# A three-pass graph kernel: node degrees counted by digits, count matrices kept as bytes, and 19 blocks with 28 gathered groups in place of 17 with 36

### What is the reference?

```
h = relu(layernorm(x))
s1[n]  = sum of h[src] over the edges with dst = n        ; cnt[n] = number of such edges
h1     = relu((s1 @ W1.T) / max(cnt,1) + b1 where cnt>0)
x      = x + (segment_sum(h1[src]) @ W2.T) / max(cnt,1) + b2 where cnt>0
h      = relu(layernorm(x))
m      = relu([h[src], emb[type]] @ msg_W.T + msg_b)      ; agg = segment_sum(m) / max(cnt,1)
out    = x + layernorm(h + agg @ upd_W.T + upd_b) * g + b
```

### What does the change do?

1. `NB` becomes (19, 19, 15): 19 blocks and 28 gathered groups in the first and second pass. Sorting, too, runs over 19 blocks.
2. `near_tab` holds bytes. In `near_of` a third instruction of ScalarE copies the unit's bf16 matrices to one of two byte buffers in the space of the former `cnt`; SP stores those. `load_near` loads bytes, with six buffers (`RING`) in place of four; `widen` reads bytes.
3. Counting by digits of the node number, not of the place in the window. `make_digits`, once, at unit 3 of block 0, splits all destinations into a low digit of 4 bits and a high digit relative to that of the block or group. `make_digit_hot(b)` makes the one-hots (18 columns) of the block before and, for blocks 1 to 10, of up to three gathered groups; `count_digits` multiplies them to 16x18 counts, `add_counts` adds each to `count2` (16 rows by low digit, 408 columns by high digit). After the pass 8 products with `take_low` turn `count2` into the column of degrees. `halve_hot`, `half_count`, `digits_of`, `make_spread`, `block_count`, the adds to `cnt`, its memset and the DMA over `count_rows` go.
4. After the first pass the bias is no product: VectorE makes product x 1/count + b1 (`rows_biased`), ScalarE takes relu of it with the scale `has`, and GpSimd makes the rest of the rounding (`row_rest`), inside `clear_sums`, in place of VectorE.

```diff
-    NB = (B + 4, B + 4, B + 2)
+    NB = (B + 6, B + 6, B + 2)
...
-    NEAR_SLOTS, RING, WIDES = 3, 4, 3
+    NEAR_SLOTS, RING, WIDES = 3, 6, 3
...
-        near_tab = nc.dram_tensor("near_tab", (NB[0], P, BUCKETS, WIN_B), bf16, kind="Internal").ap()
+        near_tab = nc.dram_tensor("near_tab", (NB[0], P, BUCKETS, WIN_B), u8, kind="Internal").ap()
...
+            def row_rest(v):
+                pool.wait_ge(first_part, v + 1)
+                nc.gpsimd.tensor_tensor(htab2[:, in_unit(v), 1, :], h_u[v], htab2[:, in_unit(v), 0, :].bitcast(fp32), ALU.subtract)\
+                    .then_inc(rest_made, 1)
...
-                        for h in range(2):
-                            pool.wait_ge(h_ready[h], 2 * STEPS)
-                        nc.gpsimd.memset(cnt, 0.0).then_inc(sums_cleared, 1)
...
-                            last = nc.scalar.activation(h_u[v][:, j, :], post_ps[v % 4][:, j, :], ACT.Relu,
-                                                        scale=rinv[:, t:t + 1])
+                            last = nc.scalar.activation(h_u[v][:, j, :], h_u[v][:, j, :], ACT.Relu, scale=has[:, t:t + 1])
...
-                    act.wait_ge(near_stored[slot], 16 * (n // NEAR_SLOTS))
...
+                act.wait_ge(near_made, 2 * n + 2)
+                if n >= 2:
+                    act.wait_ge(near_stored[n % 2], 16 * (n // 2))
+                nc.scalar.activation(near_bytes[n % 2][:, 0:m * WIN_B], near[slot][:, 0:m, :].rearrange("p j f -> p (j f)"), ACT.Copy)\
+                    .then_inc(bytes_made, 1)
...
+            def count_digits(b):
+
+                pe.wait_ge(digit_hot_ready, b)
+                pe.wait_ge(counted, COUNTS_BEFORE[b])
+                pe.wait_ge(code_T_ready, min(b + 1, STORED))
+                at = 0
+                for k, groups in enumerate(COUNTS[b]):
+                    for g in groups:
+                        for c in range(C):
+                            last = mm(digits_ps[k], digit_hot[:, at + c, 0:DIGIT], digit_hot[:, at + C + c, :],
+                                      (g, c) == (groups[0], 0), (g, c) == (groups[-1], C - 1))
+                        at += 2 * C
                 last.then_inc(digits_done, 1)
...
+            def make_digits(k):
+
+                if k == 0:
+                    for h in range(2):
+                        dve.wait_ge(h_ready[h], 2 * STEPS)
+                    steps.done(V.memset(count2[:, :], 0.0))
...
+                    steps.done(V.tensor_single_scalar(dst_high.rearrange("p g c -> p (g c)"), dst_all[:, :], 4,
+                                                      op=ALU.arith_shift_right))
+                    steps.done(V.tensor_single_scalar(dst_low.rearrange("p g c -> p (g c)"), dst_all[:, :], DIGIT - 1,
+                                                      op=ALU.bitwise_and))
+                    return
...
+            def add_counts(b):
+
+                dve.wait_ge(digits_done, b)
+                for k, groups in enumerate(COUNTS[b]):
+                    at = dve.value_load(base_high[0:1, groups[0]:groups[0] + 1], min_val=0, max_val=N // DIGIT)
+                    if COUNTS_BEFORE[b] + k > 0:
+                        dve.wait_ge(counted, COUNTS_BEFORE[b] + k)
+                    V.tensor_tensor(count2[:, bass.ds(at, HIGHS)], count2[:, bass.ds(at, HIGHS)], digits_ps[k], ALU.add)                        .then_inc(counted, 1)
```

More of the change, by code:

```diff
@@ L77, in gnn_program @@
     DIGIT = 16
-    assert WIN_B == DIGIT * DIGIT
+    HIGHS = WIN_B // DIGIT + 2
+    COUNTS = [[]] + [[range(b * GROUPS_STEP, (b + 1) * GROUPS_STEP)] for b in range(NB[0] - 1)]
+    COUNTS[-1].append(range(FIRST[0] - GROUPS_STEP, FIRST[0]))
+    for g in range(FIRST[0], GROUPS):
+        COUNTS[1 + (g - FIRST[0]) // 3].append(range(g, g + 1))
+    COUNTS_BEFORE = [sum(map(len, COUNTS[:b])) for b in range(NB[0] + 1)]
+    assert max(map(len, COUNTS)) <= GROUPS_STEP and COLS % DIGIT == 0 and N // DIGIT + HIGHS <= COLS // DIGIT
     STEPS = TILES // STEP
@@ L284, in gnn_program @@
         tile_row = take([P, TP], fp16, 2)
-        digit_mask = take([DIGIT, DIGIT, DIGIT], bf16, 2)
         coded = take([P, BC, 2 * BUCKETS], fp16, 2)
@@ L839, in _ @@
                     sp.wait_ge(sums_ready, 1)
-                    sp.dma_start(count_rows[:, :], cnt[0:1, 0:TILES * P].rearrange("a (t p) -> a t p", p=P))\
-                        .then_inc(count_rows_in, 16)
-                    for k in range(NEAR_SLOTS):
+                    for k in range(2):
                         sp.wait_ge(near_stored[k], near_stores(k))
@@ L952, in clear_sums @@
                 nc.gpsimd.memset(agg[:, TILES * P:], 0.0).then_inc(sums_cleared, 1)
+                if layer == 0:
+                    for v in range(NV - 3, NV):
+                        row_rest(v)
             def table_complete(layer):
@@ L1342, in window_count @@
                 for c in range(C):
[L1343 to L1348 removed]
+                    mm(count_ps, hot_b[s][:, c, :], ones_b[:, 0:1], c == 0, c == C - 1)
             def type_rows_of_group(s):
@@ L1622, in step @@
                         near_unit(NB[0] * U, before, before)
+                        pe.wait_ge(counted, COUNTS_BEFORE[NB[0]])
+                        for k in range(DIGIT // 2):
+                            last = mm(degree_ps, take_low[:, k, :],
+                                      count2[:, 0:TILES * P // DIGIT].rearrange("p (t k) -> p t k", k=DIGIT // 2)[:, :, k],
+                                      k == 0, k == DIGIT // 2 - 1)
+                        last.then_inc(degree_done, 1)
                         pe.wait_ge(far_ready, 1)
@@ new lines, in make_digit_hot @@
+                if b > 1:
+                    dve.wait_ge(digits_done, b - 1)
+                at = 0
+                for groups in (COUNTS[b][0:1] + [range(COUNTS[b][1][0], COUNTS[b][-1][-1] + 1)] if len(COUNTS[b]) > 1 else COUNTS[b]):
+                    n = len(groups) * 2 * C
+                    pairs = digits[:, groups[0]:groups[-1] + 1, :, :, :].rearrange("p g d c two -> p (g d c) two")
+                    last = of_pairs(digit_hot[:, at:at + n, :], columns_b[:, 0:HIGHS].unsqueeze(1).broadcast_to([P, n, HIGHS]), pairs,
+                                    ALU.is_equal)
+                    at += n
@@ L2335, in _, with window_add @@
             for layer in range(LAYERS):
-                def window_add(at, size, ps, cps, groups, blocks, added, counted, spill=None):
+                def window_add(at, size, ps, groups, blocks, added, spill=None):
                     base = dve.value_load(base_all[0:1, bass.ds(at, 1)], min_val=0, max_val=N)
@@ L2347, in window_add @@
                     V.tensor_tensor(agg[:, window], agg[:, window], ps, ALU.add).then_inc(added, 1)
-                    if layer == 0:
-                        if groups:
-                            dve.wait_ge(group_counted, groups)
-                        if blocks:
-                            dve.wait_ge(block_counted_in, blocks)
-                        V.tensor_tensor(cnt[:, window], cnt[:, window], cps, ALU.add).then_inc(counted, 1)
                 def group_add(k, blocks):
@@ L2466, in sort_step @@
                             sort_hot()
-                        elif u == 3 and b + 1 < NB[0]:
-                            digits_of(b + 1)
+                        elif u == 3 and b == 0:
+                            make_digits(0)
+                            make_digits(1)
                         elif u == 5:
@@ L2574, in _ @@
                     if layer == 0:
-                        V.memset(cnt, 0.0).then_inc(fallback_prepared, 1)
+                        V.memset(deg[:, :], 0.0).then_inc(fallback_prepared, 1)
                         dve.wait_ge(fallback_prepared, 1)
@@ L2609, in fb_window @@
                             if layer == 0:
-                                V.tensor_tensor(cnt[:, window], cnt[:, window], cnt_ps[0], ALU.add).then_inc(fb_added, 1)
+                                V.tensor_tensor(deg[:, bass.ds(w, 1)], deg[:, bass.ds(w, 1)], count_ps, ALU.add).then_inc(fb_added, 1)
                             else:
```

217 lines of the change are left out of this document (81 added, 136 removed).

### What did one profiled run look like?

One profiled execution on the slowest core, in us unless ns is written; L12 is line 12 of the kernel. 1 busy time (PEld: TensorE's weight loads), 2 busy tenths in 40 slices (PEclk: granted clock), 3 DMA queues, 4 the chain that ended last, 5 costly groups with the idle time before them and its releaser, 6 DMA issues.

```text
span 1615.5 us, 36872 instructions
## 1 busy us (share of the span) xinstructions
PE 1391.4 (86%) x14095; PEld 1264.7 (78%) x14095; DVE 1205.6 (75%) x2534; ACT 956.6 (59%) x1187; POOL 1139.8 (71%) x1092
## 2 busy tenths in 40 slices
PE   0289999999999998788888788668998999899993
PEld 0278888888988887576777667668998999899893
DVE  6799999999999972123344433467898999898896
ACT  5434444444444437366667777466777787777773
POOL 3787777777777623777777777467777777767771
PEclk9999999999999998799899999889999999999997
DMA  5444455455555546776777786755666676666652
GB/s 145 132 147 159 163 174 177 161 164 174 170 173 168 173 137 194 226 221 198 222 219 224 210 270 200 222 146 161 189 181 176 179 194 172 180 180 166 178 162 57
DMA packets 176343, 288.57 MB, mean 179 GB/s; under 512 B 28256, under 2 KB 122546, under 8 KB 176162
## 3 DMA queue, kind: packets, MB, share of 16 engines
q1 hardware_dynamic: 141858, 215.81, 42.5%
q0 software_dynamic: 34304, 70.31, 17.0%
HBM read 206.25 MB, written 79.75 MB: 177 GB/s over the span
## 4 chain that ended last, share of the span: by engine, by line
POOL 28%; PE 27%; DVE 22%; issue 14%; DMA 4%; ACT 2%; DVEq 1%; SPq 0%; POOLq 0%; ACTq 0%
PE banks L1327 27%; POOL rows_all L964 27%; DVE region_b L1832 3%; DVE region_a L1832 3%; DMA rows_all<-table,src_all 2%; DMA near_in<-near_tab 1%; DVE hot L1832 1%; DVE src_hot L1832 1%; DVE src_in_all L1832 1%; DVE region_b L1864 1%; DVE dst_slots L1832 1%; DVEq L2339 1%; DVE rows_all L2448 1%; POOL region_b L984 1%; DVE agg L2347 1%
## 5 line engine op out<-in xcount | busy, mean ns | idle before, releaser
L964 POOL DMA_INDIRECT rows_all<-table,src_all x928 | 1070.0, 1153 | 358.8 <-issue 292.0
L1254 ACT ACTIVATE region_a<-banks 128x1024 bf16<-128x1024 f32 (+2 forms) x272 | 234.7, 863 | 301.7 <-PE banks L1327 299.9
L1327 PE MATMUL banks<-region_a,htab 128*128 128x256 bf16 x2652 | 336.9, 274 | 0.0
L1269 ACT ACTIVATE near_wide<-near_in 128x1024 fp32r<-128x1024 bf16 (+1 forms) x272 | 226.3, 887 | 113.2 <-PE banks L1327 98.6
L1327 PEld LDWEIGHTS banks<-region_a,htab 128*128 128x128 bf16 (+1 forms) x2652 | 261.1, 98 | 31.6
L1327 PE MATMUL banks<-hot,rows_all 128*128 128x128 f32 (+1 forms) x2144 | 228.5, 264 | 36.2 <-DMA rows_all<-table,src_all 36.2
L1327 PEld LDWEIGHTS banks<-hot,rows_all 128*128 128x128 f32 (+1 forms) x2144 | 217.7, 165 | 45.6 <-issue 43.9
L1327 PE MATMUL banks<-near_wide,htab 128*128 128x512 f32 (+1 forms) x882 | 223.0, 404 | 18.7 <-ACT near_wide L1269 18.7
L2347 DVE TENSOR_TENSOR agg<-agg,banks 128x128 f32 (+1 forms) x165 | 53.0, 321 | 243.8 <-PE banks L1327 206.3
L1291 ACT ACTIVATE dst_wide<-dst_slots 128x1792 fp32r<-128x1792 bf16 (+1 forms) x120 | 190.1, 1584 | 37.9 <-DVE dst_slots L1832 20.0
L1327 PEld LDWEIGHTS banks<-near_wide,htab 128*128 128x128 f32 x882 | 161.1, 199 | 59.8 <-ACT near_wide L1269 30.7
(11 more groups left out here) (241 smaller groups left out, 1962.3 us busy)
## 6 DMA issues: line engine op xcount, KB each, us to landing
near_in<-near_tab SPq DMA_DIRECT2D x100, 384.0 KB, 4.1
near_tab<-region_a SPq DMA_DIRECT2D x68, 448.0 KB
near_tab<-region_a SPq DMA_DIRECT2D x68, 384.0 KB
near_in<-near_tab SPq DMA_DIRECT2D x32, 512.0 KB, 4.5
rows_all<-table,src_all POOLq DMA_INDIRECT x928
src_in_all<-src_tab SPq DMA_DIRECT2D x60, 224.0 KB
region_b<-type_tab SPq DMA_DIRECT2D x60, 224.0 KB
src_in_all<-src_tab SPq DMA_DIRECT2D x60, 192.0 KB
```

Source lines behind the costliest of these rows:

```text
L964: nc.gpsimd.indirect_dma_start(out=to[:, c, :], out_offset=None, in_=tab[layer], in_offset=bass.IndirectOffsetOnAxis(ap=cols[:, c:c + 1], ...
L1254: nc.scalar.activation(near[slot][:, at:at + own, :], near_ps[h][:, 0:own, :], ACT.Copy)\
L1269: nc.scalar.activation(wide_piece(n, h), near_slot(n)[:, :, at:at + size, :].rearrange("p b j f -> p j b f"), ACT.Copy).then_inc(near_wide ...
L1327: return nc.tensor.matmul(to, left, right, start=start, stop=stop)
```

### How long did it take before?

| engine | busy us | share of the span | instructions |
|---|---|---|---|
| TensorE (matmul) | 1391.4 | 86% | 14095 |
| VectorE | 1205.6 | 75% | 2534 |
| GpSimd | 1139.8 | 71% | 1092 |
| ScalarE | 956.6 | 59% | 1187 |

### What happened to the run time?

New time over old: 0.992, so faster.

The changed kernel takes 1605.78 us (median of 5 runs, 1599.41 to 1608.1), the kernel before 1617.19 (5 runs, 1613.15 to 1619.49): a ratio of 0.992 with an interval of 0.989 to 0.995. It is faster by 0.8%, clear of the noise, and the time lies in the range of 1555 to 1612; but the gain is 11 us where 38 were forecast. The profiled execution has a span of 1605.2 us, against 1615.5.

A forecast was written before the change was run, and what follows sets the result against it. TensorE and VectorE were taken to bound the first pass, GpSimd's gathers the second. From a 1615.5 us span, +35 (first pass), 0 (rows) and -73.5 (second pass) gave 1577, or 1579 us executed; own range 1566 to 1593, overall 1555 to 1612.

The forecast's parts named there:

- The prices of byte input and output: ScalarE: byte copies at 1.69 and 1.48 us, as for wider outputs; byte input widened at the bf16 rate.
- ScalarE's total: First pass: ScalarE busy about 475 us, with the byte copies added.
- The rows: Rows of the first products, between first and second pass: no change, 0 us (range -3 to +7).
- one to four small adds from PSUM (0.2 each, bounded by 0.15 and 0.4): First pass, VectorE: price in us of the new count adds in each block.
- but by no more than 2 us: First pass: VectorE at 25.7 to 26.9 us a block stays under TensorE's 28 to 29.
- for what it still waits: Second pass: TensorE waits 9 us, for loads behind x, on top of 315 us of work.
- ScalarE's +8: First pass: byte copies delay TensorE 0.3 us in one or two units a block, +8 us (0 to 25).
- the -2 at the start: Start of first pass: less TensorE idle as shifts stop waiting for a memset, -2 us (-6 to +3).
- Rival 2: ScalarE gets in the way in both passes, first +47, second -55 with clock at 0.92: 1609 us; chance 0.20.
- Rival 1: Gathers still bound the second pass, 311 us, and the first pass lacks ScalarE's 8: 1559 us; chance 0.20.
- Rival 3: Dear byte copy, ScalarE bounds first pass: 1770 us at twice the price; decides from 2.2 us a copy; chance 0.08.
- Rival 4: Two more blocks' windows of 256 nodes overflow and the fallback runs, about 9 ms; chance 0.02.

The follow-up runs named there:

- experiment 13: The changed kernel with 17 blocks and 36 gathered groups in the first two passes and a fourth buffer of widened near: second pass 383.1 us (one run).
- experiment 3: The changed kernel with only the register reads of the adds' places moved earlier, to units 1 to 4: 1592.63 us, ratio to before 0.985.
- experiment 12: The changed kernel with a fourth buffer of widened near and all six loads kept: 1593.14 us, ratio to before 0.985.
- experiments 5 and 6: The changed kernel with near as bf16, no byte copy, four loads: 1614.34 us; the same with the adds' places read early: 1595.51 us (one run).
- experiment 7: The changed kernel with a further narrowing copy of 512 columns on ScalarE in each first-pass unit: 1627.63 us (one run).

### Why was the prediction right and wrong?

The gain fell short by 28 us of the span, and two steps account for it: the first pass is 13.5 us over the forecast and the second 16.5 us; the other stretches take back 2.

**What was right.** The gathers bound the second pass (experiment 13) and stopped to; TensorE is late next, at 317.1 us of busy time where I had 315, under a clock that rose to 0.98. The prices of byte input and output, ScalarE's total (482.4 for 475), the third pass. ScalarE's wait of 14.3 us for the x reload fell to 1.9 with six loads; with four it is 12.9, and the pass 2.9 us longer. The rows came out at -3.8, just beyond the end of -3 to +7: a row takes 387 ns where the earlier trace rows has 376, and TensorE's busy time fell from 28.0 to 13.1 us with its second products and the transposes.

**The step that failed: "one to four small adds from PSUM (0.2 each, bounded by 0.15 and 0.4)".** The add is 0.16 us; its slot is 0.76, because its place must be read into a register first, 0.56 us of the sequencer, and nothing hides that behind a short instruction. 47 such slots are 33 us of VectorE, where I had 9. I wrote that VectorE would stop being the second bound, "but by no more than 2 us" a block; the nine blocks with four adds ask 2.4 us more (12.0 us idle before 20 adds in five blocks), and there VectorE is the bound. Price: 14.4 us (experiment 3), where the first pass is 13.5 over the forecast. The price named no row and left the read out. The profile of before could have given it: L2339 is the same read, 309 + 190 + 23 ns, though hardly any of it showed there as idle time (5.5 us before all the window adds of the first pass). VectorE's busy work was under-priced as well, by 0.7 and 1.0 us a block.

**The other step that failed: "for what it still waits", 9 us.** TensorE idles 22.4 us in the second pass, 13.4 more than that; its busy time, 317.1 for 315, and a rounding of 1 make up the rest of the 16.5. I had the loads and one sentence, that three engines would "make one another wait a little". With three buffers for two pieces a unit ScalarE runs at most one and a half units ahead of TensorE, and both wait. 12.5 us went with a fourth buffer (experiment 12), TensorE's waits for the pieces falling from 14.1 to 7.8 us, and the pass came to 325.3 and 322.0 (some 2 us more as the stretch that the forecast meant), beside its 323. That the unequal size of the pieces (1.0 and 0.6 us) makes the waits is my reading; no run shows it. The other early wait is the first groups': gathers start at 679.5 us and TensorE waits once, 4.9 us, for rows. I saw no price for that; it is in all the variants.

**Terms off by less.** TensorE's busy time in the first pass rose by 33.1 us (516.4 to 549.5, product to product), not 28. Without the byte copy it fell by 3.5 and 5.2 us (experiments 5 and 6), so most of the 5 us is the cost of the byte copy, which shows as busy time, and not a term of its own. ScalarE's +8 is 2.7 to 4.3. The first product stands 1.5 us later; I had not charged the new work ahead of it. Of the -2 at the start 0.7 came: TensorE's idle time up to 110 us went from 6.1 to 5.4 us, though the shifts of 6.3 us are gone and the new digits take 5.0 for 5.5.

**The rivals.** Rival 2 gave 575 and 341 us and 1609; measured are 576.3, 339.5 and 1605.8. It had nearly the right numbers for a largely wrong reason, by luck: in the first pass ScalarE's copy costs TensorE 2.7 to 4.3 us (experiments 5 and 6), not the 0.3 us in each of six units a block that make 34, and in the second the clock did not stay at 0.92. Only its late pieces were real. A rival that is confirmed by its total alone is not confirmed. Rival 1 (gathers at 311 us) falls with the gathers' 37.9 us of waiting for TensorE. Rival 3 falls with 1.59 us a copy; on its point of decision see experiment 7. Rival 4 falls: no such time appears.

### What carries over to other kernels?

Price an instruction by its slot, not by its duration: one whose address is read from SBUF into a register costs the read as well, 0.6 us here, wherever the instruction before it is short. The read is in no engine's busy time and in no timeline; look at the sequencer's rows in the view of its source line. Read such places early, behind long work. When a bound is taken away, the buffers between the two engines that are left decide how much of the room is used: count how far each can run ahead, and compare the waits on both sides before calling one of them the bound.

### What did the runs show of the hardware?

A copy from bf16 that ScalarE writes as bytes takes within 0.5% of the time of one that it writes as fp32r (1697 ns beside 1690 for 128x1792, 1483 beside 1478 for 128x1536), and one that reads bytes takes the same as one that reads bf16 (1047 ns for 128x1024). A register read from SBUF by VectorE's sequencer took 305 + 190 + 23 ns, and 46 ns more at the instruction that uses it; in front of adds of 0.16 us in a row it left 0.54 to 0.60 us of idle time, named "issue" or by the last add; moved behind other work it left 0.1. And an engine can take much work before it shows: 242 us of copies on ScalarE cost 3 to 4 us of a pass of 571, the next 96 cost 22.5.
